# Gated attention and mixture of experts on one core: another order in the attention stage, split fills, gathers in order of slot

## What was changed

- ScalarE now normalizes batches 1 to 7 and divides the attention weights by their sums. VectorE computes only the statistics.
- VectorE's order is another: statistics of batch b+2 right after the row maxima, `route(b + 1)`, the low weights of the batch before (in four pieces), the root of the variance, `place`, `weigh`. `weigh(0)` moves out of the head into batch 0. The page-to-expert table is no longer added to in each `place`, but computed once in the last batch.
- Head: the first fill of `slots_d` is in four parts, from a zeroed `y_s` with 4 KB per piece, and scatters of tile t wait for part t alone. The load of the shared weights is on SyncE's queue between two loads of x. TensorE runs 28 transposes ahead of its first work.
- Gathers: of the six slots of a row the lowest comes first; each gather waits only for the pages that its place in the sequence can need. Their ring has 16 places instead of 12, `BEHIND` is 26, and the sums are in two SBUF buffers instead of one PSUM bank.

```diff
@@ -60,8 +60,11 @@
 WORDS = -(-SLOT_TILES // FIELDS)
 GATHERS = TILES * TOP_K
 GATHER_PAIRS = GATHERS // 2
-BEHIND = 4 * DEEP
+GATH_RING = 16
+BEHIND = 4 * DEEP + 2
 SLOTS = SLOT_TILES * P
+FIRST_PAGES = tuple(-(-((t + 1) * TOP_K + E - 1) // 4) * 4 for t in range(TB))
+WARM = 28
...
-            for b in range(2):
-                load_x(b)
+            load_x(0)
+            sp.dma_start(sw13_raw.rearrange("p (w c n) -> p w c n", w=2, c=HC),
+                         sw13T.rearrange("w (c p) n -> p w c n", p=P)).then_inc(s_sw_raw, 16)
+            load_x(1)
             for dst, src in ((w_k, wk_), (w_q, wq), (sw2, sw2T), (w_o, wo), (w_vT, wvT)):
                 sp.dma_start(dst, src.rearrange("(c p) n -> p c n", p=P)).then_inc(s_w, 16)
+            sp.wait_ge(s_zero, 1)
+            at = 0
+            for t, to in enumerate(FIRST_PAGES):
+                if t == 1:
+                    load_x(2)
+                sp.dma_start(slots_d[at * P:to * P].rearrange("(p n r) c -> p n (r c)", p=P, r=4),
+                             y_s.rearrange("p t c -> p (t c)").unsqueeze(1).to_broadcast([P, (to - at) // 4, 4 * H])
+                             ).then_inc(s_first_pads[t], 16)
+                at = to
             sp.wait_ge(s_const, 2)
-            at = 0
-            for b in range(B):
+            for b in range(1, B):
                 to = (b + 1) * BATCH_ROWS + E
                 if b >= 2:
                     sp.wait_ge(s_sel, b - 1)
-                    load_x(b)
+                if 3 <= b + 1 < B:
+                    load_x(b + 1)
                 sp.dma_start(slots_d[at * P:to * P].rearrange("(n p) c -> p n c", p=P),
                              pad[:].unsqueeze(1).to_broadcast([P, to - at, H])).then_inc(s_pads[b], 16)
                 at = to
-            sp.wait_ge(s_table, 1)
+            sp.wait_ge(s_h, (B - 1) * HC + 1)
             sp.wait_ge(s_disp[2], 16 * BATCH_ROWS * 2)
             sp.wait_ge(s_at, 2 * (B - 1))
             for k in range(2):
                 at = ((B - 1) * EB + k * HALF) * WEXP
                 sp.dma_start(raw_last[k], wexp[:, at:at + HALF * WEXP].rearrange("p (e c) -> p e c", e=HALF)).then_inc(
...
+                if b == 0:
+                    n -= 4
                 if n in due:
                     pool.wait_ge(*due[n])
             for b in range(B):
                 pool.wait_ge(s_xn, b * TB + TB)
                 pool.wait_ge(s_slots, b + 1)
-                pool.wait_ge(s_pads[b], 16)
+                if b >= 1:
+                    pool.wait_ge(s_pads[b], 16)
                 for t in range(TB):
+                    if b == 0:
+                        pool.wait_ge(s_first_pads[t], 16)
...
             stored = 0
-            for t in range(TILES):
-                complete = min(-(-((t + 1) * TOP_K + E - 1) // 2), PAIRS)
+            for at in range(GATHERS):
+                pages = at + E
+                complete = min(-(-pages // 2), PAIRS)
                 for pair in range(stored, complete):
                     pool.wait_ge(s_store[pair % DEEP], 16 * (pair // DEEP + 1))
                 stored = complete
-                for k in range(TOP_K):
-                    at = t * TOP_K + k
-                    if at >= RING:
-                        pool.wait_ge(s_acc, at - RING + 1)
-                    ahead = at // 2 + 21
-                    if at % 2 == 0:
-                        pool.wait_ge(s_eab_ps, min(ahead + 1, PAIRS))
-                    else:
-                        pool.wait_ge(s_ehT_ps, min(ahead, PAIRS))
-                    pool.indirect_dma_start(gath[:, at % RING, :], None, slots_d[:, :],
-                                            bass.IndirectOffsetOnAxis(ap=slot_at[:, at:at + 1], axis=0),
-                                            bounds_check=SLOTS - 1, oob_is_err=False).then_inc(s_gath[at % RING], 16)
+                if at >= GATH_RING:
+                    pool.wait_ge(s_acc, at - GATH_RING + 1)
+                ahead = at // 2 + 20
+                if at % 2 == 0:
+                    pool.wait_ge(s_eab_ps, min(ahead + 1, PAIRS))
+                else:
+                    pool.wait_ge(s_ehT_ps, min(ahead, PAIRS))
+                pool.indirect_dma_start(gath[:, at % GATH_RING, :], None, slots_d[:, :],
+                                        bass.IndirectOffsetOnAxis(ap=slot_at[:, rank_of(at):rank_of(at) + 1], axis=0),
+                                        bounds_check=SLOTS - 1, oob_is_err=False).then_inc(s_gath[at % GATH_RING], 16)
...
+            def normal(b, n):
+                act.wait_ge(s_rstd, b)
+                if b >= XN_RING:
+                    act.wait_ge(s_disp[b % XN_RING], 16 * BATCH_ROWS * (b // XN_RING))
+                    act.wait_ge(s_g_ps, (b - XN_RING + 1) * HC)
+                for t in (2 * n, 2 * n + 1):
+                    act.activation(xn[b % XN_RING][:, t, :], rows_of(b)[:, t * H:(t + 1) * H], ACT.Identity,
+                                   bias=shift[:, t:t + 1], scale=rstd[:, t:t + 1]).then_inc(s_xn, 1)
+
+            def weights_of_rows(b):
+                act.wait_ge(s_ri, b + 1)
+                for c in range(HC):
+                    act.activation(p_s[:, c, :], p_s[:, c, :], ACT.Copy, scale=rinv[:, c:c + 1]).then_inc(s_p, 1)
...
+                    gate_scores(b + 1)
+                weights_of_rows(b)
                 if last:
                     high_weights_last()
...
                 act.dma_start(ysh_b[b], y_s).then_inc(s_ysh[b % 2], 16)
+                if b + 2 < B:
+                    normal(b + 2, 0)
                 act.wait_ge(s_m_ps, b + 1)
                 act.activation(m_s, chunks(ps[:, 1, :]), ACT.Copy).then_inc(s_m, 1)
+                if b + 2 < B:
+                    normal(b + 2, 1)
...
+            for _ in range(WARM):
+                pe.transpose(ps[:, 7, 0:P], ident[:], ident[:])
             turn(0)
...
+            def spread_of(b):
+                dve.wait_ge(s_x[b], 16)
+                for t in range(TB):
+                    ins = dve.bn_stats(stats[:, t, :], rows_of(b)[:, t * H:(t + 1) * H])
+                then(ins)
+                if b >= 1:
+                    dve.wait_ge(s_xn, b * TB)
+                for t in range(TB):
+                    ins = dve.bn_aggr(mv[:, t, :], stats[:, t, :])
+                then(ins)
+                dve.tensor_scalar(var[:], mv[:, :, 1], EPS, None, ALU.add).then_inc(s_var, 1)
+
+            def spread_root(b):
+                dve.wait_ge(s_std, b + 1)
+                then(dve.reciprocal(rough[:], std[:]))
+                then(dve.tensor_tensor(newt[:], rough[:], rough[:], ALU.mult))
+                then(dve.tensor_tensor(newt[:], newt[:], var[:], ALU.mult))
+                then(dve.tensor_scalar(newt[:], newt[:], -0.5, 1.5, ALU.mult, ALU.add))
+                then(dve.tensor_tensor(rstd[:], rough[:], newt[:], ALU.mult))
+
+            def normal(b):
+                for t in range(TB):
+                    dve.tensor_scalar(xn[b][:, t, :], rows_of(b)[:, t * H:(t + 1) * H],
+                                      mv[:, t, 0:1], rstd[:, t:t + 1], ALU.subtract, ALU.mult).then_inc(s_xn, 1)
+
+            def moved_mean():
+                dve.scalar_tensor_tensor(shift[:], mv[:, :, 0], -1.0, rstd[:], ALU.mult, ALU.mult).then_inc(s_rstd, 1)
...
-                for c in range(3):
-                    ins = dve.tensor_scalar(at_or_under[:, c * full:(c + 1) * full], ends[:, 1:], tile_row[:, c:c + 1], None,
-                                            ALU.is_le)
-                then(ins)
-                then(dve.tensor_reduce(gain[:], by(at_or_under, full), AX_X, ALU.add))
-                then(dve.tensor_tensor(expert[:], expert[:], gain[:], ALU.add))
...
+            def page_table():
+                for c in range(3):
+                    for n in range(2):
+                        at = 1 + n * (B * full // 2)
+                        then(dve.tensor_scalar(at_or_under, ends[:, at:at + B * full // 2], tile_row[:, c:c + 1], None,
+                                               ALU.is_le))
+                        then(dve.tensor_reduce(gains[:, c, n:n + 1], at_or_under, AX_X, ALU.add))
+                then(dve.tensor_reduce(gain[:], gains[:], AX_X, ALU.add))
...
             def low_weights(b):
                 dve.wait_ge(s_whi, b + 1)
-                dve.scalar_tensor_tensor(weights_of(b, 1), raw_weights(b), W_UP, weights_of(b, 0),
-                                         ALU.mult, ALU.subtract).then_inc(s_wlo, 1)
+                for e in range(EB):
+                    dve.scalar_tensor_tensor(weights_of(b, 1)[:, e], raw_weights(b)[:, e], W_UP, weights_of(b, 0)[:, e],
+                                             ALU.mult, ALU.subtract).then_inc(s_wlo, 1)
...
+                if b == 0:
+                    weigh(0)
+                if b + 2 < B:
+                    spread_of(b + 2)
                 dve.wait_ge(s_ex, b * HC + HC)
                 dve.reciprocal(rinv[:], rsum[:]).then_inc(s_ri, 1)
```

(121 more changed lines are left out.)

1 line of the change is left out of this document (removed).

## The program it belongs to

```python
xn = layernorm(x)
# attention over channels, per batch
q, k, v = xn @ Wq, xn @ Wk, xn @ Wv
w = softmax(q^T k / sqrt(8))            # 256 x 256
s = (w @ v^T)^T @ Wo
# experts: 3 of 8 groups by their best score, then 6 of their experts
scores = softmax(xn @ gate_weight.T)
combine = top 6 of the scores in the chosen groups, divided by their sum
y = sum over e of combine[:, e] * ((silu(xn @ w1[e].T) * (xn @ w3[e].T)) @ w2[e].T)
shared = (silu(xn @ sw1.T) * (xn @ sw3.T)) @ sw2.T
out = x + s * silu(y + shared)
```

## The kernel as it stood

| | before |
|---|---|
| median of 3 runs | 680.14 us (678.96 to 682.39) |
| profiled execution, its own time | 679.0 us |
| its span | 677.2 us |
| busy: TensorE, VectorE, ScalarE, GpSimd | 552.8, 509.5, 337.6, 404.5 us |
| mean granted TensorE clock | 0.904 of full speed |

### Its profile

How to read it: one execution, slowest core, us unless ns; L and a number is a source line. 1 busy time by engine, 2 the same in 40 slices (tenths; PEclk the granted TensorE clock), 3 DMA queues, 4 the chain that set the end, 5 groups by cost and what they waited for, 6 DMA issues and landing times.

```text
span 677.2 us, 14098 instructions
## 1 busy us (share of the span) xinstructions
PE 552.8 (82%) x3728; PEld 462.4 (68%) x3728; DVE 509.5 (75%) x1421; ACT 337.6 (50%) x684; POOL 404.5 (60%) x401
## 2 busy tenths in 40 slices
PE   4778795978779695957099999999999999999950
PEld 3565674847566584835089998888887888888840
DVE  5987878696887878693045558898888898988864
ACT  3422525352442635244066666666666666666640
POOL 1067576656767677677400037776776767767674
PEclk9969697877979697898589999999999999999985
DMA  9999586593929435347446679999999999999983
GB/s 304 395 390 393 212 293 220 182 330 94 367 110 343 165 126 179 108 142 161 135 143 198 203 223 322 330 330 326 328 327 315 309 339 330 324 333 312 322 256 106
DMA packets 134042, 174.78 MB, mean 258 GB/s; under 512 B 12242, under 2 KB 120530, under 8 KB 133074
## 3 DMA queue, kind: packets, MB, share of 16 engines
q1 hardware_dynamic: 109506, 107.76, 47.5%
q0 software_dynamic: 18432, 50.36, 22.7%
q10 hardware_dynamic: 6032, 15.76, 7.0%
HBM read 81.56 MB, written 92.27 MB: 257 GB/s over the span
## 4 chain that ended last, share of the span: by engine, by line
PE 48%; DVE 29%; DMA 12%; issue 6%; POOL 3%; ACT 1%; POOLq 0%; DVEq 0%; ACTq 0%; SPq 0%
PE ps L712 15%; DMA early<-slots_d,slot_at 8%; PE ps L732 6%; PE ps L700 6%; PE ps L619 6%; PE ps L603 4%; PE ps L591 4%; PE ps L625 4%; DVE w_all L912 3%; PE ps L722 3%; DVE work L992 2%; DMA slots_d<-early 2%; POOL early L423 2%; POOL slots_d L403 2%; DVE early L771 2%
## 5 line engine op out<-in xcount | busy, mean ns | idle before, releaser
L403 POOL DMA_INDIRECT slots_d<-early,slot_at x192 | 208.0, 1083 | 121.0 <-issue 48.6
L423 POOL DMA_INDIRECT early<-slots_d,slot_at x192 | 194.4, 1012 | 143.3 <-PE ps L722 77.1
L712 PE MATMUL ps<-w_all,work 128*128 x1344 | 166.6, 274 | 0.3 <-DVE work L992 0.3
L712 PEld LDWEIGHTS ps<-w_all,work 128*128 128x128 f16 x1344 | 130.8, 98 | 16.5 <-issue 0.9
L992 DVE SCALAR_TENSOR_TENSOR work<-ps,work 128x512 f16<-128x512 f32 x112 | 76.8, 686 | 46.3 <-ACT work L532 46.3
L700 PE MATMUL ps<-ident,work 128*128 128x128 f32 x448 | 70.4, 280 | 30.4 <-DMA work<-slots_d 18.0
L975 DVE SCALAR_TENSOR_TENSOR ps<-early,wk,ps 128x256 f32<-128x256 f32 x160 | 77.8, 486 | 22.3 <-DMA early<-slots_d,slot_at 19.6
L732 PE MATMUL ps<-w_all,work 128*128 x672 | 91.8, 273 | 0.6 <-DVE work L1005 0.6
L532 ACT ACTIVATE work<-ps 128x512 f16<-128x512 f32 x112 | 66.5, 594 | 32.7 <-PE ps L700 32.0
L539 ACT ACTIVATE work<-ps 128x256 f32<-128x256 f32 x112 | 42.9, 383 | 77.0 <-PE ps L712 76.3
L700 PEld LDWEIGHTS ps<-ident,work 128*128 128x128 f32 x448 | 51.4, 142 | 41.7 <-DVE work L992 22.3
(11 more groups left out here) (141 smaller groups left out, 768.3 us busy)
## 6 DMA issues: line engine op xcount, KB each, us to landing
work<-slots_d SPq DMA_DIRECT2D x112, 256.0 KB
slots_d<-early SPq DMA_DIRECT2D x112, 256.0 KB
slots_d<-pad SPq DMA_DIRECT2D x7, 3072.0 KB, 16.8
w_all<-in_wexp ACTq DMA_DIRECT2D x7, 1536.0 KB
slots_d<-pad SPq DMA_DIRECT2D x1, 7168.0 KB, 29.6
s_all<-in_x SPq DMA_DIRECT2D x8, 512.0 KB, 5.0
ysh_d<-work ACTq DMA_DIRECT2D x8, 512.0 KB, 3.8
early<-ysh_d SPq DMA_DIRECT2D x32, 128.0 KB
```

What stands on the lines that cost most here:

```text
L403: pool.indirect_dma_start(slots_d[:, :], bass.IndirectOffsetOnAxis(ap=slot_at[:, at:at + 1], axis=0), xn[b % XN_RING][:, t, :], None, boun ...
L423: pool.indirect_dma_start(gath[:, at % RING, :], None, slots_d[:, :], bass.IndirectOffsetOnAxis(ap=slot_at[:, at:at + 1], axis=0), bounds_ ...
L712: mm = pe.matmul(ps[:, 2 + p % 2, h * 2 * I:(h + 1) * 2 * I], xT[p % 2][:, x_low, h, k, :], w16[:, bass.ds(at + (w_low * WEXP + k * 2 * I) ...
```

## A guess before measuring

The prediction took the first stage to be bound by a loop over the batches in which VectorE and TensorE take turns. Its terms: 680 - 26 - 2 - 4 - 10 = 638 us, between 624 and 660.

## Timing with the edit

The kernel now needs 8.6% less time.

| | before | after |
|---|---|---|
| median | 680.65 us (678.96 to 682.39) | 621.66 us (620.43 to 623.62) |
| span of the profiled execution | 677.2 us | 619.0 us |
| mean granted TensorE clock | 0.904 | 0.941 |

Ratio 0.9136, 95% interval 0.9099 to 0.9172: 59 us less.

A forecast was written before the change was run, and what follows sets the result against it.

The forecast's parts named there:

- VectorE's turn would shorten by some 9.5 us: First stage, per batch: normalizing, low weights and the page table leave VectorE's turn, some 9.5 us less.
- GpSimd's 32 us per batch: First stage: GpSimd issues 24 scatters per batch, 1.083 us plus 0.25 us between them, besides waiting in places for TensorE.
- 34 us per batch, counted seven times, 26 us in all: First stage's loop over the batches: a batch estimated at 34 us, 3.8 less, seven times, 26 us.
- TensorE's own work at some 30 us per batch: First stage: TensorE's own work per batch, some 30 us, named among what comes next after VectorE's turn.
- The head: Start of the kernel: weighing deferred and the fill split, 2 us less.
- The strongest way to the other side: ScalarE's new work and scatters' waits hold batches at 38 us or more, page table late, little end gain: 685 us; slower 0.04.
- The second stage: TensorE idles 12.4 us before the transposes not due to loads; later sums with more slack give back about 4.
- The end: After the last store: gathers in order of slot leave only the last two or three, about 10 us less.

## Review

### Why the prediction was wrong

**Main cause of the measured 59 us: one batch of the first stage no longer takes 37.3 us, since normalizing and the low weights left VectorE's turn.** Before the change VectorE and TensorE took turns, with slots every 37.3 us. After it the slots come every 30.0 us, and GpSimd's scatters, 32.1 us per batch, are the bound: with the sixth copy of each row left out, 20 scatters per batch instead of 24, the slots still came every 30.0 us, and the kernel took 608.43 us instead of 621.66. With both pieces put back in VectorE's turn (the statistics and the root of the variance with the normalizing), all else left as changed, slots came every 35.6 us and the kernel took 650.38 us instead of 621.66: 28.7 of the 59 us hang on the two. The low weights alone, put back, cost 4.3 us (625.95). The other half of the 59 us is made up of smaller parts, given below.

The waits of GpSimd before its scatters (total us, times, longest us), before the change:

```profile
POOL slots_d L403 <- PE ps L591: 17.2, 6, 2.9
...
POOL slots_d L403 <- PE ps L580: 9.4, 6, 2.6
POOL slots_d L403 <- PE ps L619: 8.6, 13, 1.3
```

and after it:

```profile
POOL slots_d L432 <- PE ps L654: 3.0, 10, 0.3
POOL slots_d L432 <- PE ps L670: 2.7, 7, 0.9
```

**What held.** The prediction said that VectorE's turn would shorten by some 9.5 us, that the statistics and low weights would fill its earlier idle time and overrun it, and that GpSimd's 32 us per batch would be the next bound or near it. In one batch, from the writing of the slots to the shared expert's hidden product that ends VectorE's turn, it took 13.67 us before (254.07 to 267.74) and 3.93 after (212.69 to 216.62), 9.7 less. The batch itself became 7.3 us shorter, as part of the work came back ahead of the slots. VectorE's waits for TensorE's counts, its earlier idle time, fell from 29.5 to 9.1 us in the stage. A scatter issued every 1.337 us gives 32.1 per batch.

**The step that failed: 34 us per batch, counted seven times, 26 us in all.** The first stage gave 44.4 us, of which 39.9 lie between the first scatter and the last. Two parts of the term were too small:

- The 34 us were GpSimd's 32 and, by their difference, 2 for its waits on TensorE. The scatters took 32.1 with these waits in it, 5.0 less than the 37.1 before, where 3.8 had been forecast. GpSimd's waits on TensorE fell from 39.7 us in the whole stage to 8.1, 1.0 per batch, and a scatter itself from a mean of 1083 to 1028 ns. The waits hung on the loop: with both pieces back in VectorE's turn they were 34.4 us again, while taking the waiting instructions out of the kernel before left its time at 679.22 us beside 679.86.
- Seven batches were counted, as for a loop that hands on to a last batch. But the last batch's scatters had taken 37.4 us behind its slots before the change and now run at 32.1 as well, so the 5.0 us count eight times: 40 us.

**TensorE's part of the loop shrank too.** The prediction put TensorE's own work at some 30 us per batch. That holds for the kernel before. The stretch from 50 us to the last slots, before and then after:

```profile
50.00:293.00 243.00, 199.58 (x839) 155.64 (x838) 190.68 (x641) 100.46 (x155) 166.03 (x155) 0.85 0.62 221
```

```profile
50.00:240.00 190.00, 171.75 (x832) 133.41 (x831) 166.55 (x586) 113.87 (x187) 146.03 (x143) 0.96 0.76 274
```

The columns are the stretch, its length, the busy us of TensorE's matmuls and loads, VectorE, ScalarE and GpSimd, the granted clock, the DMA share and GB/s. Matmuls kept TensorE busy for 30.6 us of a batch of 37.3 before, and for 27.1 of one of 30.0 after. It idled for 43.4 of 243 us at a granted clock of 0.85 before, and for 18.2 of 190 us at 0.96 after. With the two pieces back on VectorE, and the 28 extra transposes at the start kept, the clock was 0.87 and the idle time 45.5 of 228 us in the loop. So it was moving the two pieces, and not those transposes, that raised the clock in the loop.

**The head: 2 us forecast, 4.5 measured.** The first scatter starts at 31.1 instead of 35.7 us. The first slots are written 2.6 us earlier, at 30.0 instead of 32.6. The other 2 us are a wait: before, the scatter waited for the fill of `slots_d` until 3 us after its slots were ready; after, it waits for the slots alone.

**The rest of the first stage.** 44.4 us less in all, of which 28.8 hang on the two pieces and 4.5 on the head. The 11 that remain fit the loop that stayed 35.6 instead of 37.3 us with both pieces put back (7 x 1.7 = 12). Off VectorE's loop there were still the page table, about 1.4 us per batch, and the division by the sums, 1.2. That they are the cause is argued from their durations and was not run.

**The strongest way to the other side** was that ScalarE's new work and the pacing waits hold each batch at 38 us, and that the page table comes late. ScalarE had room: in the stretch above it was busy for 114 of 190 us. The pacing waits did not hold the loop before the change, as said, and after it they cost GpSimd 1.0 us per batch. The table was being read back from 271.27 us on, 17.7 before the second stage's first load, which started at 289.00, right behind the landing of the last scatter.

**The second stage: 4 us forecast, 9.0 measured.** The forecast was that later sums with more slack would give back some of TensorE's idle time. VectorE's waits for gathers fell from 19.9 us to 0.6. With the gathers in the old order, but the ring of 16 and the distance of 26 kept, the stage was 301.9 us long as against 301.0 after and 310.0 before, and none of VectorE's waits for gathers lay inside it, where 12.2 us of them had before. So the order gave 1 of the 9 us at most. Sums put back in PSUM left the time at 621.61 us. By what is left over, the ring and the distance gave most of the 9; that they did was not run. The size was taken too small.

**The end: 10 us forecast, 4.8 measured.** Order by slot works as said: with the old order the kernel took 628.37 us, 6.7 more. But before the change nine gathers started after the last store had landed, 1.3 us apart, so that leaving two or three of them is worth 8 to 9 us and not 10. And four were left, which gave 6.5 us. Against that the last store took 4.03 us to land where it had been 2.64; why it did was not looked into. This miss is in the other direction, and without it the time would have been further outside the range.

The forecast's four terms add up to 42 us; the measured ones, 39.9, 4.5, 9.0 and 4.8, to 58.2.

### What to carry to other kernels

When the engine that sets a loop gets lighter, look for the engine that binds next, set the bound at its bare pace and ask of each of its waits whether it was caused by the loop: those shrink with it. Count how often the new bound applies: for an engine that falls behind its producer it applies to every batch, the last too. A turn in which only one engine works is the place to take work out of, and an idle place of the same engine takes it at little cost until the next engine's pace is reached.

### What the runs showed of the hardware

- A scatter of 128 rows by indirect DMA occupied GpSimd for at least 0.97 us, with 0.30 us to the next, so 1.28 us at best, in every kernel here; a gather took at least 0.99 us. The Trainium skill's page "Perfetto Trace Analysis", section "DMA Instruction — SWDGE (GPSIMD)", says that the end which the profiler gives such an instruction is the end of descriptor generation and not of the movement. The trace agrees: the last scatter starts at 286.46 us and holds GpSimd for 0.97 us, and its data landed 2.41 us after the start. So GpSimd's busy time is the pace at which scatters can be issued, and the data comes on top only at the end.
- The granted clock of TensorE in the loop over the batches rose from a mean of 0.85 to 0.96, which is a mix over time of its levels of 1.2 and 2.4 GHz, while its idle time fell from 43.4 of 243 us to 18.2 of 190 and the matmuls of a batch stayed the same.
- A sum with both operands in SBUF took a mean of 483 ns, and one with the running sum in PSUM 486 ns.
